# First best key of a 1024-key tile: two VectorE passes and a rank product replaced by one fixed matrix on TensorE

**Profile.** How to read it: one execution, slowest core, us unless ns; L and a number is a source line. 1 busy time by engine, 2 the same in 40 slices (tenths; PEclk the granted TensorE clock), 3 DMA queues, 4 the chain that set the end, 5 groups by cost and what they waited for, 6 DMA issues and landing times. The chain is left out here.

```text
span 5534.1 us, 75548 instructions
## 1 busy us (share of the span) xinstructions
PE 4918.6 (89%) x23936; PEld 3698.1 (67%) x23936; DVE 4475.2 (81%) x7803; ACT 3606.5 (65%) x7666; POOL 2436.8 (44%) x1540
## 2 busy tenths in 40 slices
PE   7999899999999996767777779898989989998987
PEld 6888788888888884555555545555555555555655
DVE  4333588888888885677767789999999999999998
ACT  3333577777777773333222258888888888788877
POOL 1000000000000002343344358888888888879897
PEclk9999999999999998888888889999999999999999
DMA  5665433333333332233222234444444444444443
GB/s 188 208 213 196 129 91 92 92 92 91 88 89 86 90 92 93 95 105 104 91 91 91 91 122 135 139 142 139 145 143 139 146 136 150 132 145 136 147 133 121
DMA packets 471612, 684.72 MB, mean 124 GB/s; under 512 B 99889, under 2 KB 230961, under 8 KB 471218
## 3 DMA queue, kind: packets, MB, share of 16 engines
q1 hardware_dynamic: 471218, 679.89, 39.5%
HBM read 478.43 MB, written 201.33 MB: 123 GB/s over the span
## 5 line engine op out<-in xcount | busy, mean ns | idle before, releaser
L1616 PE MATMUL p_bank<-p_g_h,p_win 128*128 128x512 f32 (+1 forms) x3328 | 1453.9, 437 | 152.3 <-POOL p_g_l L1344 77.7
L1616 PE MATMUL p_bank<-p_g_l,p_win 128*128 128x512 f32 (+1 forms) x3328 | 1347.3, 405 | 0.0
L1354 POOL TENSOR_TENSOR p_total<-p_total,p_bent 128x512 f32<-128x512 f32 x800 | 1127.8, 1420 | 246.5 <-ACT p_bent L1420 246.5
L1616 PEld LDWEIGHTS p_bank<-p_g_h,p_win 128*128 128x128 f32 (+1 forms) x3328 | 649.3, 195 | 520.8 <-issue 263.1
L605 DVE TENSOR_REDUCE p_nmax<-p_score 128x1 f32<-128x1024 f32 x512 | 627.2, 1225 | 165.8 <-PE p_score L484 165.7
L572 ACT ACTIVATE p_e_h<-p_turned 128x512 fp32r<-128x512 f32 x1024 | 556.7, 597 | 290.2 <-PE p_turned L496 290.0
L1344 POOL TENSOR_TENSOR p_g_l<-p_full,p_g_h 128x512 fp32r<-128x512 f32 (+1 forms) x416 | 688.1, 1654 | 102.0 <-ACT p_g_h L1387 87.6
L1616 PEld LDWEIGHTS p_bank<-p_g_l,p_win 128*128 128x128 f32 (+1 forms) x3328 | 653.7, 196 | 106.8
L855 POOL MEMSET p_ident<- 128x128 f32 x1 | 0.2, 205 | 1525.6 <-POOLq L362 1525.6
L612 DVE TENSOR_TENSOR p_e_l<-p_turned,p_e_h 128x512 fp32r<-128x512 f32 x1024 | 656.0, 682 | 11.1 <-ACT p_e_h L572 2.1
L562 ACT ACTIVATE p_expd<-p_score,p_nmax 128x1024 f32<-128x1024 f32 x512 | 574.3, 1122 | 11.0 <-DVE p_nmax L605 11.0
(11 more groups left out here) (196 smaller groups left out, 8501.8 us busy)
## 6 DMA issues: line engine op xcount, KB each, us to landing
p_win<-chosen SPq DMA_DIRECT2D x416, 256.0 KB, 2.8
p_win<-chosen SPq DMA_DIRECT2D x416, 192.0 KB, 3.1
p_f_win<-feat_rows SPq DMA_DIRECT2D x208, 256.0 KB, 3.7
p_f_win<-feat_rows SPq DMA_DIRECT2D x208, 192.0 KB, 4.1
p_x_tok<-in_x SPq DMA_DIRECT2D x16, 2048.0 KB, 10.8
qk_hi<-p_qk_out SPq DMA_DIRECT2D x64, 512.0 KB, 2.7
qk_lo<-p_qk_out SPq DMA_DIRECT2D x64, 512.0 KB, 3.6
v_split<-p_v_out SPq DMA_DIRECT2D x64, 512.0 KB, 3.2
```

Source lines behind the costliest of these rows:

```text
L1354: pool.tensor_tensor(row, row, bent[:, g, j - 1, :], ALU.add).then_inc(pool_added, 1)
L1616: ins = pe.matmul(bank[:, g, j, :], win[rows, v % 2, c, t * P:(t + 1) * P], gg[rows, v % 2, c, :], start=c == 0 and part == 0, stop=c == 1 ...
```

**Timings so far.**

| what | value |
|---|---|
| time, median of 3 | 5527.1 us (5525.05 to 5530.7) |
| the profiled execution | 5535.87 us, span 5534.1 us |
| busy, share of the span | PE 89%, PEld 67%, DVE 81%, ACT 65%, POOL 44% |
| mixing phase, one batch (2404.9 to 2531.4 us, 126.5 us) | PE 94.89, DVE 91.70, ACT 36.74, POOL 52.14 us busy |
| the same stretch, granted TensorE clock | 0.87 of full speed |

**Task.**

```python
norm = feat / jnp.maximum(jnp.linalg.norm(feat, axis=-1, keepdims=True), 1e-12)
A = jnp.einsum('bnc,cc,bcm->bnm', norm, W, jnp.swapaxes(norm, 1, 2))
A = A.reshape(b, n, t, nd)          # n = 1024 tokens, t = 32 frames of nd = 32 keys
top_A = jnp.argmax(A, axis=-1)      # first best key of each frame
top_feat = local_feat[jnp.arange(b)[:, None, None], jnp.arange(t)[None, None, :], top_A]
```

**Patch.** GpSimd's rank product and VectorE's second maximum and comparison go. TensorE transposes `equal` itself (`turn_equal`), ScalarE copies the result to SBUF as bf16 (`copy_equal`), and TensorE multiplies it by a fixed 128x128 matrix `first` (`first_match`): 1 on the diagonal, -1 for every earlier key of the same frame. The sum is 1 only at the first match, and ScalarE's Relu on the way out makes the rest 0 (`one_hot`, two halves). The similarities of a tile are issued in two halves with `turn_equal` between them. ScalarE and TensorE now handle tile t-1 ahead of stage t; before, they did it behind. To find PSUM banks the sums of the norms use `proj` in place of `stat`.

```diff
@@ gpsimd
-            def similar(b, t):
-                pool.wait_ge(eq_done, b * NT + t + 1)
...
-                                   ranks, ALU.mult).then_inc(rank_done, 1)
...
+                        lambda: pool.memset(first_f[:], -1.0),
+                        lambda: pool.affine_select(out=first_f[:], in_=first_f[:], compare_op=ALU.is_ge, fill=0.0,
+                                                   base=-1, pattern=[[1, P]], channel_multiplier=-1),
+                        lambda: pool.affine_select(out=blocks, in_=blocks, compare_op=ALU.is_ge, fill=0.0,
+                                                   base=0, pattern=[[-M, P // M], [0, M]], channel_multiplier=1),
+                        lambda: pool.tensor_tensor(first_f[:], first_f[:], ident[:], ALU.add),
+                        lambda: pool.tensor_copy(first[:], first_f[:])):
@@ scalar
-            def hot(b, t):
-                act.wait_ge(hot_stored[t % 2], 16 + b * 16 * (NT // 2) + t // 2 * 16)
-                act.wait_ge(hot_turned, b * NT + t + 1)
-                act.activation(oh_out[:, t % 2], oh_ps[:], ACT.Copy).then_inc(hot_out, 1)
+            def copy_equal(b, u):
+                act.wait_ge(eq_turned, b * NT + u + 1)
+                act.activation(matched[:].rearrange("p (j q) -> p j q", q=P), equal_ps, ACT.Copy).then_inc(eq_copied, 1)
+
+            def one_hot(b, u):
+                act.wait_ge(hot_stored[u % 2], 16 + b * 16 * (NT // 2) + u // 2 * 16)
+                for h in range(2):
+                    act.wait_ge(hot_full, 2 * (b * NT + u) + h + 1)
+                    act.activation(oh_out[:, u % 2, 4 * h:4 * h + 4, :],
+                                   hot[:, 1 - h, :].rearrange("p (j q) -> p j q", q=P), ACT.Relu).then_inc(hot_out, 1)
+
+            def similar(b, t):
+                if t > 0:
+                    copy_equal(b, t - 1)
+                    one_hot(b, t - 1)
...
             def turn(b, inside):
                 if inside:
-                    hot(b - 1, NT - 1)
+                    copy_equal(b - 1, NT - 1)
                 for g in range(2 * KC):
+                    if inside and g == 2:
+                        one_hot(b - 1, NT - 1)
...
-            pipeline(act, lambda b, t: None, stage, turn, hot)
+            pipeline(act, similar, stage, turn)
@@ vector
-            def first_best(b, u):
-
-                dve.wait_ge(rank_done, b * NT + u + 1)
-                dve.tensor_reduce(best[:, u % 2, :], ranked[:, u % 2, :].rearrange("p (t m) -> p t m", m=M),
-                                  AX.X, ALU.max).then_inc(best_done, 1)
...
-                                  ALU.is_equal).then_inc(hot_done, 1)
-
@@ tensor
-            def turn_hot(b, u):
-                pe.wait_ge(hot_done, b * NT + u + 1)
-                pe.wait_ge(hot_out, b * NT + u + 1)
+            def turn_equal(b, u):
+                pe.wait_ge(eq_done, b * NT + u + 1)
+                if b * NT + u > 0:
+                    pe.wait_ge(hot_out, 2 * (b * NT + u))
                 for j in range(NT):
-                    ins = pe.transpose(oh_ps[:, j, :], onehot[:, u % 2, j * P:(j + 1) * P], ident_b[:])
-                ins.then_inc(hot_turned, 1)
...
+                    ins = pe.transpose(equal_ps[:, j, :], equal[:, u % 2, j * P:(j + 1) * P], ident_b[:])
+                ins.then_inc(eq_turned, 1)
+
+            def first_match(b, u):
+                pe.wait_ge(eq_copied, b * NT + u + 1)
+                for h in range(2):
+                    pe.matmul(hot[:, 1 - h, :], first[:], matched[:, h * HALF:(h + 1) * HALF],
+                              start=True, stop=True).then_inc(hot_full, 1)
...
                 if t < NT - 1:
-                    similarities(b, t + 1)
+                    similarities(b, t + 1, 0)
+                if t > 0:
+                    turn_equal(b, t - 1)
+                if t < NT - 1:
+                    similarities(b, t + 1, 1)
+                if t > 0:
+                    first_match(b, t - 1)
```

**Forecast.** With no engine full, a chain through the next batch's stages on TensorE, ScalarE and VectorE was taken to set the batch. 4.7 us per batch, 33 over seven, plus 3 for extra matmuls: 5527 + 36 = 5563 us, range 5530 to 5585.

**Effect.** The edit cost 1.4% of the run time.

The changed kernel takes 5604.9 us (median of four runs) against 5528.9 us for the kernel before in the same runs: ratio 1.0136, 95% interval 1.0118 to 1.0154. It is slower by 76 us, about twice the 36 us forecast, and outside the range of 5530 to 5585.

The account below looks back on a forecast made before the run.

Parts of the forecast that it names:

- the 36 us forecast: Whole kernel: 33 us over seven batches and 3 us for extra matmuls in the last batch, added to 5527 us.
- VectorE's 3.1 us per tile: Mixing phase: 3.13 us of VectorE work removed per tile, 25 us per batch, expected not to be all on the path.
- The root of the group variance: Stage 6, ScalarE: root about 7.4 us after the variance matmuls instead of 5.2; with their later start, about 7.7 us later.
- The sums of stages 3 and 5: TensorE: variance matmuls start 3 us later behind first_match of tile 4; the sum of squares is delayed 2.5 us likewise.
- The norm's root: After the group variance: root, put at 2486.03 before, comes about 7.7 us later; behind it VectorE saves 3.1 us.
- The net of 4.7 us per batch: Mixing phase: roots about 7.7 us later against VectorE's 3.1 us saving, 4.7 us more per batch, 33 us over seven.
- The way to the other side: If ScalarE's order costs less than counted, VectorE's relief shows: about 5470 us; faster by over 0.2% had chance 0.14.
- the 8 us per batch: VectorE's relief at stages 6, 7 and the turn, coming through if ScalarE's order costs less than counted: 8 us per batch.

**Why the prediction had the side right and the size wrong.**

The change takes a second maximum and comparison off VectorE and puts a ScalarE copy, two matmuls and a Relu in their place. It made the kernel 76 us slower (5604.9 against 5528.9 us). Two causes were shown by runs, and the larger was not in the prediction:

1. **GpSimd's bias addition slid beside VectorE's unit vectors: 43.6 us.** Deleting the rank product also deleted the wait that held the addition back until the next batch's first tile was marked. The addition (8.95 us a batch) then ran beside VectorE's clamp of the norms and the scaling to unit vectors, which took 4.02 and 7.20 us a batch in place of 2.31 and 3.26; in the first batch's preparation the unit vectors took 11.45 us in place of 3.26. Over the kernel these lengths grew by 39.9 us. With that one wait put back alone, the changed kernel took 5561.3 us and the unit vectors 3.26 us again. The same addition moved early in the kernel before, with nothing else changed, cost 70.8 us: 57 in the unit vectors, and most of the rest in TensorE matmuls at the lower clock.
2. **ScalarE and TensorE handle the previous tile ahead of the next batch's stages, each waiting for the other.** With cause 1 removed, 31 us of loss remained. With ScalarE's roots of stages 6 and 7 also taken ahead of the tile, the kernel took 5513.1 us, and with TensorE's sums of stages 3 and 5 ahead of the matrix as well 5463.9 us. The work was the same in all three; only places in two engines' lists differed.

Step by step:

- *VectorE's 3.1 us per tile are mostly off the path.* Right. VectorE's busy time in a batch fell from 91.7 to 70.7 us, and the batch grew by 10.1 us.
- *The root of the group variance comes 7.4 us after its sums, not 5.2, because ScalarE first sees a tile of similarities, the transposes, the matrix and a Relu through.* Right: the sums ended at 2489.99 us, the root started at 2497.34, and VectorE sat 6.67 us idle for it.
- *The sums of stages 3 and 5 wait 2.5 and 3 us for a copy that ScalarE makes after its squares.* Right: 2.26 and 2.60 us in the trace.
- *The norm's root comes as much later, and behind it VectorE only saves 3.1 us.* This is the step that failed. Behind that root the prediction had a saving and no cost. It counted what the change takes from VectorE and gave no term to what GpSimd would do once its rank product was gone. The missing term is cause 1: 39.9 us by the lengths of the instructions, 43.6 us when the wait was put back, which also ended a shorter collision that the clamp already had in the kernel before. The time it gives for the norm's root, 2486.03 us, is also misread: that is the start of VectorE's clamp, and ScalarE's root started at 2483.79.
- *The net of 4.7 us per batch (a root 7.7 us later, less 3.1, which is 4.6), and 5563 us in all.* With the addition held the batch took 129.8 against 126.5 us, 3.3 more, and the kernel 5561.3 us. That the forecast stands so near this is partly luck, because several terms that it left out nearly cancel. Two made the batch shorter: VectorE's scaling of stage 3, with no rank product beside it (4.61 against 6.38 us), and the clamp (0.17 against 2.31). Two made it longer, both with TensorE at its lower clock: the variance sums (8.73 against 7.03) and the first tile of similarities (13.6 against 12.4).
- *The way to the other side: about 5470 us if ScalarE's order costs less than counted.* The condition was too narrow. Putting the whole previous tile behind the stage on both engines, as the kernel before did, made it 5655.8 us, because TensorE then waited 167.5 us for copies behind ScalarE's squares, 95.6 in the changed kernel. Only a mixed order, stage first where the chain passes and tile first elsewhere, gave 5463.9 us, and that run also has the addition held, the short clamp and similarities at the full clock. So the nearness to 5470 is no proof of the 8 us per batch it was worked out from.

**What to carry to other kernels.**

When work is deleted from an engine, its waits are deleted too: look up what follows it in that engine's list, where that will now run, and what runs on the other engines there. When a step that was one engine's becomes a round trip between two engines with fixed lists, place each half by what it stands in front of; here the same operations ran at 5655.8, 5604.9 and 5463.9 us (the last with the GpSimd addition held) by their places alone. Here an instruction whose median was unchanged and whose longest was ten times that was being shut out by another engine: read minimum, median and longest, not the mean. A delay need not cost what the instruction lengths say: 8.2 us more of unit vectors per batch made the batch 10.2 us longer, because TensorE, left idle, came back at the lower clock.

**What the runs showed of the hardware.**

A VectorE multiplication of 128x512 by a column, SBUF to SBUF, that takes 0.48 us took up to 4.71 us when a GpSimd addition of two SBUF tensors ran beside it, about the length of one GpSimd instruction (8.95 us for two), while its neighbours kept 0.47 us. So it is not slowed down in proportion: it ends about when the GpSimd instruction ends. The changed kernel, one batch (start, duration):

```profile
2508.06 4.50 POOL L880 TENSOR_TENSOR p_x_tok<-p_x_tok,p_bet 128x2048 f32<-128x2048 f32 x1
2508.57 4.02 DVE L1035 TENSOR_SCALAR p_nstd<-p_nstd 128x8 f32<-128x8 f32 x1 [3.04 <-ACT p_nstd L947]
2512.52 4.49 POOL L880 TENSOR_TENSOR p_x_tok<-p_x_tok,p_bet 128x2048 f32<-128x2048 f32 x1
2512.86 4.43 DVE L1038 TENSOR_SCALAR p_work<-p_y,p_nrec 128x512 f32<-128x512 f32 x1
```

The clamp ends at 2512.59, the first addition at 2512.56; the first unit vector ends at 2517.29, the second addition at 2517.01. The Trainium skill says in "SBUF — State Buffer", section "Who interferes with whom", that VectorE in a two-port mode and GpSimd take a shared pair of ports for a whole instruction, and the other fully blocks. The trace agrees, by the 4.71 us.

The clamp of the norm, 8 numbers per partition, took 2.31 us in the kernel before, and 0.17 us in most batches once VectorE came to it after GpSimd's subtraction had ended (the changed kernel with the addition held). The kernel before already paid for one such collision per batch. The clamp in all batches, before and with the addition held (least, median and longest in ns):

```profile
L1030 DVE TENSOR_SCALAR p_nstd<-p_nstd x8: 2306/2307/2314, 2234.0 to 3117.6; 128x8 f32<-128x8 f32 x8
```

```profile
L1036 DVE TENSOR_SCALAR p_nstd<-p_nstd x8: 171/172/2310, 2234.7 to 3144.6; 128x8 f32<-128x8 f32 x8
```

One batch of each, the subtraction and the clamp:

```profile
2484.98 3.33 POOL L871 TENSOR_TENSOR p_o_l<-p_o_l,p_o_h 128x1024 fp32r<-128x1024 f32 x1
2486.03 2.31 DVE L1030 TENSOR_SCALAR p_nstd<-p_nstd 128x8 f32<-128x8 f32 x1
```

```profile
2493.28 2.34 POOL L872 TENSOR_TENSOR p_o_l<-p_o_l,p_o_h 128x1024 fp32r<-128x1024 f32 x1 [1.78 <-ACT p_o_h L908]
2496.09 0.17 DVE L1036 TENSOR_SCALAR p_nstd<-p_nstd 128x8 f32<-128x8 f32 x1 [3.04 <-ACT p_nstd L948]
```

TensorE's granted clock fell to the lower of its two levels (1.2 GHz) where the engine stood idle: in the kernel before it was 0.50 from 2487.2 to 2494.3 us, where TensorE did nothing. The same tile of similarities took 11.06 us at a granted clock of 1.00, 12.4 at 0.88 and 13.85 at 0.78.
